# Attention layer of a three-layer kernel as sixteen rounds, with projections of split fp32r products

## The edit

Layer b becomes sixteen rounds of 8 positions: eight self-attentions, then eight cross-attentions that read the sums of the first eight back from DRAM. The weights of one kind of attention are held split into a high and a low fp32r part, loaded and split at the start and again near the middle of the layer; the inputs of the projections are split too, and a projection is three fp32r products where it was one fp32 product. The list of fill work has one half projection in every position, and what it leaves in PSUM is read in the next position, by ScalarE first of all, and by VectorE after the masking of a unit. PSUM has six banks in turn and one pair for scores. Values are weighed two units at a time.

```diff
...
-    FIRST, LAST = -3, B
-    POSITIONS = range(2 * NU)
+    ROUNDS = 2 * B
+    FIRST, LAST = -2, ROUNDS
...
+        wq, wk, wv, wo = (sb(n, [P, 2, KT, D], F32R) for n in ("wq", "wk", "wv", "wo"))
+        stage = sb("stage", [P, KT, D])
...
+            0: [("q", 1, 1)],
+            1: [("k", 1, 1)],
+            2: [("v", 0, 1)],
+            3: [("v", 1, 1), ("turn", 0, 2), ("turn", 1, 2)],
+            4: [("o", 0, -1)],
+            5: [("enc", 0, 2), ("enc", 1, 2), ("o", 1, -1)],
+            6: [("q", 0, 2)],
+            7: [("k", 0, 2)],
...
+        BANKS = 6
...
+        score = ctx.enter_context(nc.psum_tensor("b_score", [P, 2, BANK], F32))
...
+        WEIGHTS_AT = {(FIRST, 3): 0, (FIRST, 5): 1, (FIRST + 1, 0): 2, (FIRST + 1, 2): 3,
+                      (B - 2, 1): 4, (B - 2, 4): 5, (B - 2, 7): 6, (B, 6): 7}
...
+            def load_x(v):
+                if not there(v):
+                    return
+                turn_filled.need(sp, v - 1, 2)
+                if kind(v) == CROSS:
+                    x_out.need(sp, v - B, 1)
+                src = (hid, mid_out)[kind(v)][batch(v)]
+                sp.dma_start(xt[:], tokens(src)).then_inc(x_in.sem, 16)
...
+            def stack(v, h):
+                if not there(v):
+                    return
+                score_filled.need(sp, v - 1, (h + 1) * HALF)
+                for which, st, order in ((0, qst, Q_PARTS), (1, kst, K_PARTS)):
+                    qk_out[which][h].need(sp, v, 2)
+                    for c, part in enumerate(order):
+                        sp.dma_start(st[c * DH:(c + 1) * DH, h, :, :].bitcast(F32),
+                                     scratch[kind(v)][which][batch(v), part, h * HH * DH:(h + 1) * HH * DH, :].rearrange(
+                                         "(h d) n -> d h n", d=DH)).then_inc(stacked[h].sem, 16)
...
+            def body(v):
+                if v > FIRST:
+                    load_x(v + 2)
+                load_encoded(v + 2)
+                load_mask(v + 1)
+                put(v + 1, 1, 0)
+                load_residual(v - 1)
+                stack(v + 1, 0)
+                put(v + 1, 0, 1)
+                put(v + 1, 1, 1)
+                if v == B - 3:
+                    load_weight(4)
+                if v == B - 2:
+                    load_weight(5)
+                stack(v + 1, 1)
+                if v == B - 2:
+                    load_weight(6)
+                if v == B - 1:
+                    load_weight(7)
+                store(v - 1)
+                put(v + 2, 0, 0)
+
+            for v in range(FIRST, LAST + 1):
+                body(v)
+            sp.wait_ge(x_out.sem, x_out.at(ROUNDS, 0))
 
         @block.gpsimd
...
+            def project(name, v, n, w, src, filled):
+
+                at = claim(pe, name, v, n)
                 for j in range(2):
-                    m = col + (2 * u + j) * P
+                    m = (2 * n + j) * P
                     for k in range(KT):
-                        mm = nc.tensor.matmul(at[:, j * S:(j + 1) * S], w[:, k, m:m + P], src[:, k, :],
-                                              start=(k == 0), stop=(k == KT - 1))
+                        for c, (x, y) in enumerate(((0, 0), (0, 1), (1, 0))):
+                            mm = nc.tensor.matmul(at[:, j * S:(j + 1) * S], w[:, x, k, m:m + P], src[:, y, k, :],
+                                                  start=(k == 0 and c == 0), stop=(k == KT - 1 and c == 2))
...
+                before = units_before(1, v, u)
                 if before:
-                    masked[before[0]].need(pe, before[1], before[2] + 1)
+                    masked.need(pe, before[0], before[1] + 1)
...
+            def weigh(v, pair):
+
+                if not there(v):
+                    return
+                at = claim(pe, "w", v, pair)
+                for x in range(2):
+                    u = 2 * pair + x
+                    h, q, four = unit(u)
+                    pt_done.need(pe, v, (u + 1) * TT)
+                    if u == 0:
+                        v_done.need(pe, v, TT)
+                    for k in range(TT):
+                        for j in range(G):
+                            head = (h * HH + four * G + j) * DH
+                            nc.tensor.matmul(at[j * DH:(j + 1) * DH, x * P:(x + 1) * P], val[v % 2][:, k, head:head + DH],
+                                             pt[:, slot(v, u), k, j * P:(j + 1) * P],
+                                             start=(k == 0), stop=(k == TT - 1), tile_position=(0, j * DH))
+                for x in range(2):
+                    u = 2 * pair + x
+                    inverse_done.need(pe, v, u + 1)
                     for j in range(G):
...
+                        mm = nc.tensor.matmul(at[j * DH:(j + 1) * DH, (2 + x) * P:(3 + x) * P],
+                                              inverse[:, u, j:j + 1].broadcast_to([P, DH]), ident[:],
+                                              start=True, stop=True, tile_position=(0, j * DH))
...
+            def body(v):
+                for p in range(NU):
+                    scores(*unit_at(v, p + 2))
+                    turn_probs(*unit_at(v, p))
+                    if p % 2 == 0:
+                        w, u = unit_at(v, p - 2)
+                        weigh(w, u // 2)
+                    fill(v, p)
...
+                nc.scalar.activation(lnp[:, 0], lnT[:], ACT.Copy).then_inc(ln_high.sem, 1)
...
+            def high(v, which, h):
+                if not there(v):
+                    return
+                before = (v, 0) if h else (v - 1, 1)
+                qk_out[which][before[1]].need(act, before[0], 2)
...
+            def low(v, which, h):
+                if not there(v):
+                    return
+                qk_high[which].need(dve, v, h + 1)
+                for j in range(2):
+                    k = 2 * h + j
+                    last = nc.vector.scalar_tensor_tensor(parts[which][:, 1, j, :], bank("qk"[which], v, h)[:, j * S:(j + 1) * S],
+                                                          bias_of(kind(v), which, k), parts[which][:, 0, j, :].bitcast(F32),
+                                                          ALU.add, ALU.subtract)
+                last.then_inc(qk_low[which].sem, 1)
...
+            def divide(v, pair):
+                if not there(v):
+                    return
+                h, q, _ = unit(2 * pair)
+                pv_done.need(dve, v, pair + 1)
+                if pair % 2 == 0:
+                    cx_low.need(dve, v - 1, h + 1)
+                at = bank("w", v, pair).rearrange("p (x n) -> p x n", x=4)
+                nc.vector.tensor_copy(spread[:], at[:, 2:4, :])
                 nc.vector.drain()
...
+                nc.vector.tensor_tensor(cx[:, 2 * h:2 * h + 2, q * P:(q + 1) * P], at[:, 0:2, :], spread[:],
+                                        ALU.mult).then_inc(cx_done.sem, 1)
...
+            def body(v):
+                for p in range(NU):
+                    soften(*unit_at(v, p + 2))
                     if p == 0:
...
+                        low(v + 1, 1, 0)
+                    if p == 1:
+                        low(v + 1, 0, 1)
+                        normalise(v + 2)
+                        context_low(v - 1, 1)
                     if p == 2:
...
+                        low(v + 1, 1, 1)
+                        apply(v + 2)
                     if p == 4:
...
+                        set_mask(v + 1)
+                    if p == 5:
+                        turned_low(v + 2)
+                        residual_sum(v - 1, 0)
                     if p == 6:
...
+                        residual_sum(v - 1, 1)
+                        encoded_low(v + 2)
+                    if p == 7:
+                        low(v + 2, 0, 0)
+                        context_low(v, 0)
+                    if p % 2 == 0:
+                        w, u = unit_at(v, p - 2)
+                        divide(w, u // 2)
+                    invert(*unit_at(v, p + 1))
+                    if (v, p) in WEIGHTS_AT:
+                        low_weight(WEIGHTS_AT[v, p])
...
```

More of the change, by code:

```diff
@@ L877, in attention_layer, with kind, batch, there @@
     SELF, CROSS = 0, 1
-    FIRST, LAST = -3, B
-    POSITIONS = range(2 * NU)
+    ROUNDS = 2 * B
+    FIRST, LAST = -2, ROUNDS
+    def kind(v):
+        return v // B
+    def batch(v):
+        return v % B
+    def there(v):
+        return 0 <= v < ROUNDS
     def unit(u):
@@ L884, in unit, with unit_at, units_before, slot @@
         return half, tile, four
[L886 to L922, removed]
+    def unit_at(v, p):
+        return v + p // NU, p % NU
+    def units_before(n, v, u):
+        at = v * NU + u - n
+        return divmod(at, NU) if at >= 0 else None
+    def slot(v, u):
+        return (v * NU + u) % PTS
+    def mask_of(v):
+        return 0 if v < B else (v + 1) % 2
     with ExitStack() as ctx:
@@ L977, in attention_layer @@
+        w_in = [sig(f"w_in{n}", 1, 16) for n in "qkvo"]
```

(145 more changed lines are left out.)

668 lines of the change are left out of this document (258 added, 410 removed).

## What the kernel has to compute

```python
b, s, d = 8, 256, 512          # 16 heads of 32
def attention(q, k, v, mask):
    scores = einsum('bhqd,bhkd->bhqk', q, k) / sqrt(32)
    scores = scores * mask - 10000.0 * (1.0 - mask)
    return einsum('bhqk,bhkd->bhqd', softmax(scores), v)

ln_out = layernorm(hidden_states, ln1_s, ln1_b)
q, k, v = split(ln_out @ w_qkv + b_qkv, 3)
x = hidden_states + merge_heads(attention(q, k, v, ltor_mask)) @ w_ao + b_ao
ln_out = layernorm(x, ln2_s, ln2_b)
q = ln_out @ w_q + b_q
k, v = split(encoder_states @ w_kv + b_kv, 2)
x = x + merge_heads(attention(q, k, v, cross_mask)) @ w_co + b_co
return x + gelu(layernorm(x, ln3_s, ln3_b) @ w1 + b1) @ w2 + b2
```

## The kernel as it stood

| | before |
|---|---|
| median of three runs | 2075.54 us (2073.58 to 2075.81) |
| profiled execution, its own time | 2075.23 us |
| its span in the trace | 2073.4 us |
| mean granted TensorE clock | 0.946 |
| TensorE matmul busy | 1848.8 us (89%) |
| TensorE weight load busy | 1207.3 us (58%) |
| VectorE busy | 1185.4 us (57%) |
| ScalarE busy | 1050.9 us (51%) |
| first transposes of layer b on TensorE | 789.73 us after the start |
| last store of layer b issued | 1674.4 us after the start |

### Its profile

One profiled execution on the slowest core, in us unless ns is written; L12 is line 12 of the kernel. 1 busy time (PEld: TensorE's weight loads), 2 busy tenths in 40 slices (PEclk: granted clock), 3 DMA queues, 4 the chain that ended last, 5 costly groups with the idle time before them and its releaser, 6 DMA issues. The chain is left out here.

```text
span 2073.4 us, 32615 instructions
## 1 busy us (share of the span) xinstructions
PE 1848.8 (89%) x12032; PEld 1207.3 (58%) x12032; DVE 1185.4 (57%) x2735; ACT 1050.9 (51%) x2298; POOL 138.0 (7%) x95
## 2 busy tenths in 40 slices
PE   3779999999999864889999999999988749999999
PEld 2324344344443323657776776767656438999988
DVE  5667677676766311656767676766665536333332
ACT  1346666675665621546666666666665433111121
POOL 3010110110000000010001000000000000000000
PEclk7779999999999977799999999999999979999999
DMA  5222323222221008365545454455450333000000
GB/s 163 84 77 74 98 74 98 78 84 88 63 68 63 12 9 274 75 154 121 128 113 128 114 127 123 122 129 125 114 129 27 92 99 122 21 21 21 21 21 21
DMA packets 159374, 185.36 MB, mean 89 GB/s; under 512 B 25072, under 2 KB 115312, under 8 KB 159216
## 3 DMA queue, kind: packets, MB, share of 16 engines
q1 hardware_dynamic: 159216, 183.27, 32.5%
HBM read 119.78 MB, written 63.44 MB: 88 GB/s over the span
## 5 line engine op out<-in xcount | busy, mean ns | idle before, releaser
L733 DVE TENSOR_REDUCE a_mx<-a_mscore 128x2 f32<-128x1024 f32 x256 | 312.9, 1222 | 184.7 <-PE a_mscore L428 183.4
L1393 ACT ACTIVATE b_pr<-b_t,b_nmax 128x256 f32<-128x256 f32 x512 | 253.8, 499 | 182.5 <-DVE b_nmax L1503 182.5
L584 ACT ACTIVATE a_pt<-a_escore 128x1024 f32<-128x1024 f32 x256 | 262.5, 1025 | 163.4 <-PE a_escore L416 162.9
L1499 DVE TENSOR_TENSOR b_t<-b_score,b_mask 128x1024 f32<-128x1024 f32 x128 | 155.9, 1218 | 158.8 <-PE b_score L1281 158.8
L1503 DVE CUSTOM_DVE_ANT_0 b_t<-b_t,b_minus 128x256 f32<-128x256 f32 x512 | 196.7, 439 | 16.9
L1820 ACT ACTIVATE c_gT<-c_d,c_b 128x256 f32<-128x256 f32 x128 | 53.6, 470 | 264.2 <-PE c_d L1745 264.1
L1405 ACT ACTIVATE b_pt<-b_d 128x512 f32<-128x512 f32 x256 | 138.8, 591 | 75.9 <-PE b_d L1293 70.9
L1293 PE MATMUL b_d<-b_ident,b_pr 128*128 128x128 f32 x1024 | 142.4, 280 | 20.1 <-DVE b_cxT L1523 8.0
L416 PEld LDWEIGHTS a_escore<-a_qst,a_kst 50*128 50x128 f32 x512 | 49.6, 190 | 177.8 <-ACT a_pt L584 106.0
L416 PE MATMUL a_escore<-a_qst,a_kst 50*128 50x512 f32 x512 | 132.6, 514 | 22.7 <-ACT a_pt L584 22.5
L428 PE MATMUL a_mscore<-a_kst,a_qst 48*128 48x512 f32 x512 | 117.9, 454 | 36.1 <-DVE a_mx L733 26.5
(11 more groups left out here) (137 smaller groups left out, 3252.2 us busy)
## 6 DMA issues: line engine op xcount, KB each, us to landing
b_qst<-b_q SPq DMA_DIRECT2D x96, 256.0 KB, 5.0
b_kst<-b_k SPq DMA_DIRECT2D x96, 256.0 KB, 7.1
b_q<-b_parts SPq DMA_DIRECT2D x64, 256.0 KB, 2.8
b_k<-b_parts SPq DMA_DIRECT2D x64, 256.0 KB, 2.8
a_qst<-a_q_parts SPq DMA_DIRECT2D x192, 64.0 KB, 2.2
a_kst<-a_k_parts SPq DMA_DIRECT2D x192, 64.0 KB, 2.2
a_k_parts<-a_kparts SPq DMA_DIRECT2D x32, 256.0 KB, 2.3
a_q_parts<-a_qparts SPq DMA_DIRECT2D x32, 256.0 KB, 2.4
```

What stands on the lines that cost most here:

```text
L584: nc.scalar.activation(pt[:, at % RING, :, :], escore[:], ACT.Exp, scale=SCALE).then_inc(exp_done.sem, 1)
L733: nc.vector.tensor_reduce(mx[:, q, 2 * pair:2 * pair + 2], mscore[:], AX_X, ALU.max).then_inc(max_done.sem, 1)
L1393: last = nc.scalar.activation(pr[:, u % 2, j, :], t[:, u % 2, j, :], ACT.Exp, scale=-1.0, bias=nmax[:, u, j:j + 1], accum_out=esum[:, u, j ...
L1499: nc.vector.tensor_tensor(t[:, u % 2], score[:, u % 2].rearrange("p x (y n) -> p (x y) n", y=2), mask[a][:, q, :].unsqueeze(1).broadcast_t ...
```

## Timing with the edit

The edit saved 6.9% of the run time.

The kernel after took 1931.05 us (median of four runs, 1929.60 to 1936.42) against 2075.68 us before, a ratio of 0.931 with a 95% interval of 0.929 to 0.933. The profiled execution took 1936.42 us, with a span of 1934.6 us against 2073.4 us.

A forecast was written before the change was run, and what follows sets the result against it. The prediction took TensorE to bound layer b. From 2075 us it took 63 us for steady batches and 45 us for the ends, and added 5 us for splitting weights: 1972 us, range 1935 to 2020 us.

The forecast's parts named there:

- The bound: Layer b, steady state: TensorE bounds it, with matmuls busy 95.97 us of the middle 100 us, one batch.
- The price of a product: Layer b projections: three fp32r products for one fp32 save about 0.5 us per half, 8 to 9 us a batch.
- VectorE and ScalarE: Layer b: each gains some 5 us a batch, to near 75 and 70 us, under TensorE's 87 or so.
- the term of 91 us a batch: Layer b, steady state: a batch takes 91 us, 9 less, with some small waits staying.
- the saving of 63 us: Layer b, steady batches: 9 us less a batch over about seven batches.
- small waits of 4 us: Layer b: later PSUM reading with six banks takes back some of TensorE's 4 us idle; some small waits stay.
- a sum of 87 us for TensorE: Layer b: TensorE needs 87 us or so a batch after the cheaper projections.
- The ends: Layer b's ramp and drain: one round as the unit saves another 45 us; splitting weights costs some 5 us back.
- The way to the other side: Layer b: one score pair and a busier VectorE run in series with TensorE, positions 6.6 us or above, 2090 us; slower: 0.04.

## Looking back

### Why the prediction had the direction right and the size too low

The prediction was 1972 us with a range of 1935 to 2020 us; the kernel took 1931 us against 2076 us before. It was faster, as forecast with a chance of 0.93, but by 145 us and not by 103 us.

**The main cause of the gain.** TensorE bounds the layer, and the change gives it less to do in every steady batch; the new rounds also shorten the ends of the layer. By the two traces, of 139 us between the spans, 104 us are steady work (eight batches of 87.8 us where they were 100.8 us) and 35 us lie at the ends. With the projections put back to one fp32 product in the new order, the kernel took 1997.5 us, so the fp32r products are worth 66.5 us there. The same run is 76.5 us faster than the kernel before, and that is the new order with its buffers: 5.0 us a batch, 40 us in all, and 36 us at the ends. This second part can be lost whole. With the work that reads the fills (the projections and transposes that each position does beside its unit) placed ahead of the masking of the next unit on VectorE the kernel took 2078.2 us, with five banks in turn 2004.8 us, with four and a second pair for scores 2116.4 us, and with early reading, four banks and two pairs together in the new rounds 2120.0 us. In the new rounds TensorE runs almost without gaps only with masking first and six banks together.

**The bound.** The prediction said that TensorE bounds the layer in steady state. This held. TensorE was busy for 202.5 of 208 us in the self-attention rounds of the kernel after, at a clock of 1.00. In the rounds of cross-attention it held less fully: 289.7 of 310 us, with waits for banks that VectorE had still to read.

**The price of a product.** It said that half a projection in three fp32r products saves about 0.5 us, 8 to 9 us a batch, and took the wide halves (values and output) to cost what the narrow ones (queries and keys) cost, since their shown lengths are alike. From start to start a wide fp32 half took 3.13 us and a narrow one 3.37 us, so the reading was off; but the scores behind it took 0.89 us and 0.67 us, and together the two kinds did cost the same, 4.02 and 4.04 us. That they did is luck. With the scores counted a half saves 0.63 to 0.69 us, near 10.5 us a batch. In the new order a batch took 87.8 us with fp32r products and 95.8 us with fp32 ones, 8.0 us, as TensorE with the longer products is idle for only 2.2 us of a batch, where it is idle for 4.1 us with the shorter ones. In the old order the same products took 7.9 us off a steady batch and 56.3 us off the whole.

**VectorE and ScalarE.** It said that they would need near 75 and 70 us a batch and stay below TensorE. By the windows VectorE needs 177.85 / 208 x 42.4 + 261.33 / 310 x 45.4 = 74.5 us and ScalarE 66.5 us. This held too.

**The step that failed.** It is the term of 91 us a batch, and the saving of 63 us made from it. The prediction added small waits of 4 us to a sum of 87 us for TensorE. Measured, TensorE is busy for 202.46 / 208 x 42.4 + 289.65 / 310 x 45.4 = 83.7 us of a batch and idle for 4.1 us, 87.8 us in all. So the waits were right and TensorE's sum was too high by 3 us, for two reasons. The work outside the fill was taken as unchanged at 2.43 us a position, and the scores as untouched by the product ahead of them, but two positions of that work take 4.16 us where they took 4.86 us: the scores are 0.19 us shorter behind an fp32r product of queries or keys, twice, and paired weighing is 0.30 us of it. Paired weighing, 2.4 us a batch on TensorE alone, was put at nothing. With values weighed one unit at a time the kernel took 1981.4 us, 50 us more; 19 us are TensorE's rows, and 18 us stand in the trace from 860 us to 1500 us as added waits for banks that VectorE had still to read, which makes up the 37 us by which this trace is longer. And the saving was multiplied by seven batches, though the ends had been reckoned on top of eight. The 41 us between 63 and 104 are thus 26 us from a batch of 87.8 us and not 91 us, 6 us from one of 100.8 us before and not 100 us, and 9 us from the eighth batch.

**The ends.** The prediction took 45 us off for ramp and drain and put 5 us back for splitting weights, without a working for either. What the two traces leave beside the steady rounds is 35 us, 5 us below. Much of it may be one kind of wait: before, TensorE waited 12.8 us near the start of the layer and 6.4 us near its end for stacked keys to come back from DRAM, after 1.1 us in all. Against it the first transposes come 4.5 us later, and two rounds at the handover between the kinds are slow (48.0 and 49.4 us). No run takes the ends apart. The traces are 139 us apart and the medians 144.6 us, since the profiled execution of the kernel after was 5 us above its median.

**The way to the other side.** The prediction named, at 2090 us and positions of 6.6 us, a VectorE whose chain runs in series with TensorE because there is one pair of banks for scores. The kernel as it is does not do this, but it is one placement away from it. With VectorE's readers of the fills ahead of its next masking, they wait for high parts (166.5 us from 860 us to 1500 us) that ScalarE makes behind its exponentials, and these wait for VectorE's own row minima. A round took 51.3 us in self-attention and 53.7 us in cross-attention, 6.4 and 6.7 us a position; TensorE waited 77.6 us for the masking, 43 times, and the time was 2078.2 us. What saves the kernel after is the order of work on VectorE, masking first, of which the prediction made nothing. The Trainium skill, in Perfetto Trace Analysis under Optimization Strategy, says that the same gap repeated for a stretch on the engine that should be saturated can mean that there is not enough SBUF or PSUM for the next tile. The runs agree: taking one bank of six away cost 74 us, and the repeated gap before the transposes of probabilities is a wait for the low part of the keys, 22.7 us with five banks and 16.5 us with six.

**Left open.** The runs put back single choices and one set of them, so how the 76.5 us divide between rounds and buffers is not settled; the parts do not add up. The old interleaved order with six banks and one pair for scores was not tried, nor was one pair with four banks. Nor were clock and waits taken apart in the slow variants.

### What to carry to other kernels

When TensorE bounds a stretch, sum its rows position by position from start to start, with what stands behind a changed product too, and treat waits as a separate term that a new placement of readers can remove or multiply. Look for circles between engines that work through their lists in order: if VectorE waits for a piece that ScalarE makes only after work which waits for VectorE, the two run in series. Put the work that frees TensorE, here the masking, ahead of such a wait, and pay for the later reading with banks. Before sharing out PSUM, count how long each bank is held by its last reader: here giving two of six banks to a second pair for scores cost 185 us, and the waits for banks ended with VectorE, which reads most fills after ScalarE.

### What the runs showed of the hardware

A gap on TensorE can cost more than its length. In the run with the readers of the fills ahead of the masking, the scores behind a gap of 2.99 us took 1.19 us as a group, at a granted clock of 0.50 (from 1006 us to 1008 us), and those 8.5 us later 0.64 us, at 1.00; the mean granted clock from 880 us to 1080 us was 0.94, and 1.00 in the rounds of self-attention of the kernel after. At 0.50 of full speed TensorE runs at 1.2 GHz and at 1.00 at 2.4 GHz. The Trainium skill, in TensorE: Matmul & The Clock Gate, Part 1, says that the throttled state is the default and that activity releases it, which these rows agree with. Part of what the variants with long waits cost can thus be the clock: over the whole execution it was 0.950 in the kernel after, 0.923 in this run and 0.924 with four banks and two pairs for scores, but 0.949 with values weighed one unit at a time, where it explains nothing.

An fp32 product delays what follows it by more than the distance to the next row shows. The group of scores behind half a projection of queries in fp32 was 0.67 us long to the next start, behind the same in three fp32r products 0.48 us. Both figures were the same in the old order and in the new one. Behind a wide fp32 half the scores took 0.89 us.
